# Bursts of products of a zero column on TensorE, and new orders on every engine

## The diff under test

A buffer `still` of two bfloat16 columns is set to zero by VectorE at the head of its list. A new function `keep_warm` issues four matmuls on it: a stationary 128x128 and a moving 128x512, both the zero column repeated, written to a PSUM bank that the next user of the bank overwrites. Its first argument is only a number of the burst. Twenty bursts stand in TensorE's list: four ahead of the first tile, and sixteen between the call that turns the attention output of the last slot but one (`turn_out(18)`) and the list's end, the last three of them behind the last `down`. Beside this the order of the calls is another one on every engine and on the queue that issues the DMAs, and with it the PSUM bank of nearly every product. No other call is added or taken away.

```diff
--- before.py
+++ after.py
@@ -189,6 +189,7 @@
         half_neg = sb("half_neg", [P, BW], F32)
         eps = sb("eps", [P, BW], F32)
         zero = sb("zero", [P, 2, HEADS], F32)
+        still = sb("still", [P, 2], BF16)
         spare = sb("spare", [1, MOMENTS + 1], F32)
 
 
@@ -408,115 +409,115 @@
                 sp.dma_start(o_dram[t * P:t * P + n, :], res[0:n, t % RS, :]).then_inc(S[f"out{t % RS}"], 16)
 
             load_tok(0)
+            load_tok(2)
             load_first(0)
             load_tok(1)
             load_first(1)
-            load_tok(2)
             load_first(2)
             load_x(1)
...
+            def keep_warm(i, b):
+
+                pe.wait_ge(S["still_set"], 1)
+                for _ in range(4):
+                    mm(bank[b][:, :], still[:, 0:1].to_broadcast([P, P]), still[:, 0:1].to_broadcast([P, 512]), start=True, stop=True)
 
...
-            embed_direct(0, 0)
-            embed_direct(1, 1)
-            embed_direct(2, 2)
-            embed_high(3, 3)
-            embed_high(4, 4)
-            embed_low(3, 3)
-            embed_low(4, 4)
-            embed_high(5, 5)
-            embed_low(5, 5)
...
+            keep_warm(0, 0)
+            keep_warm(3, 1)
+            keep_warm(1, 2)
+            keep_warm(2, 3)
+            embed_direct(0, 4)
+            embed_direct(1, 5)
+            embed_direct(2, 6)
+            embed_high(3, 7)
+            embed_low(3, 7)
+            embed_high(4, 0)
+            embed_low(4, 0)
+            embed_high(5, 1)
+            embed_high(6, 2)
+            turn_ln1(0, 3)
+            embed_low(5, 1)
             pe.wait_ge(S["h_ready"], 1)
...
+            pe.wait_ge(S["prod_ready"], 46)
+            up(24, 0, 0, 1)
             pe.wait_ge(S["sg_ready"], 47)
+            keep_warm(6, 7)
             pe.wait_ge(S["sg_ready"], 48)
+            up(24, 1, 2, 4)
+            pe.wait_ge(S["prod_ready"], 47)
+            down(20, 6)
             pe.wait_ge(S["dn_read"], 20)
+            keep_warm(15, 3)
             pe.wait_ge(S["prod_ready"], 48)
+            down(21, 5)
+            keep_warm(4, 7)
             pe.wait_ge(S["sg_ready"], 49)
+            keep_warm(7, 0)
+            pe.wait_ge(S["sg_ready"], 50)
+            down(22, 2)
+            pe.wait_ge(S["dn_read"], 21)
+            down(23, 6)
+            pe.wait_ge(S["prod_ready"], 49)
+            keep_warm(14, 1)
             down(24, 3)
+            pe.wait_ge(S["prod_ready"], 50)
+            keep_warm(10, 4)
+            keep_warm(9, 7)
+            keep_warm(16, 0)
...
+
+            def fill_still():
+
+                dve.memset(still[:, :], 0.0).then_inc(S["still_set"], 1)
 
...
-            keep_h(0, 0)
+            fill_still()
             w_low(0)
+            keep_h(0, 4)
+            keep_h(1, 5)
             stats1(0)
             w_low(1)
             x_low(3)
+            keep_h(2, 6)
```

More of the change, by code:

```diff
@@ new lines, in _ @@
+            turn_ln1(9, 0)
+            pe.wait_ge(S["rest_ready"], 4)
+            score(0, 1, 7)
+            embed_low(12, 5)
+            pe.wait_ge(S["h_ready"], 12)
+            score(0, 2, 1)
+            pe.wait_ge(S["s_read"], 1)
+            score(0, 3, 2)
+            pe.wait_ge(S["ln1t_ready"], 10)
+            score(0, 4, 0)
+            pe.wait_ge(S["s_read"], 2)
+            project_qk(4, 7)
+            pe.wait_ge(S["s_read"], 3)
+            score(0, 5, 1)
+            pe.wait_ge(S["s_read"], 4)
@@ new lines, in _ @@
+            score(1, 0, 2)
+            pe.wait_ge(S["s_read"], 5)
+            score(1, 1, 0)
+            pe.wait_ge(S["s_read"], 6)
+            score(2, 0, 1)
+            pe.wait_ge(S["h_ready"], 13)
+            turn_shifts(0, 5)
+            pe.wait_ge(S["s_read"], 7)
+            score(2, 1, 2)
+            pe.wait_ge(S["s_read"], 8)
+            score(2, 2, 0)
+            pe.wait_ge(S["sh_read"], 1)
+            score(2, 3, 5)
+            pe.wait_ge(S["gv_ready"], 1)
+            score(2, 4, 3)
@@ new lines, in _ @@
+            pe.wait_ge(S["s_read"], 9)
+            turn_shifts(1, 1)
+            embed_low(13, 4)
+            pe.wait_ge(S["sh_read"], 2)
+            embed_high(14, 1)
+            pe.wait_ge(S["s_read"], 10)
+            scores_t(0, 0, 2)
+            pe.wait_ge(S["h_ready"], 14)
+            scores_t(0, 1, 4)
+            pe.wait_ge(S["s_read"], 11)
+            score(2, 5, 0)
+            pe.wait_ge(S["s_read"], 12)
+            project_qk(5, 5)
+            pe.wait_ge(S["s_read"], 13)
+            scores_t(0, 2, 3)
@@ new lines, in _ @@
+            score(4, 3, 0)
+            pe.wait_ge(S["aot_ready"], 2)
+            compress(1, 2)
+            pe.wait_ge(S["rest_ready"], 7)
+            turn_heads(2, 4)
+            pe.wait_ge(S["s_read"], 22)
+            scores_t(3, 0, 6)
+            scores_t(3, 1, 3)
+            pe.wait_ge(S["s_read"], 23)
+            score(4, 4, 5)
+            pe.wait_ge(S["s_read"], 24)
+            project_out(0, 0)
+            pe.wait_ge(S["exp_ready"], 17)
+            score(4, 5, 6)
+            project_out(1, 4)
@@ new lines, in _ @@
+            pe.wait_ge(S["prod_ready"], 10)
+            scores_t(8, 0, 1)
+            pe.wait_ge(S["exp_ready"], 44)
+            weigh(7, 5)
+            pe.wait_ge(S["s_read"], 49)
+            score(9, 4, 3)
+            pe.wait_ge(S["s_read"], 50)
+            score(9, 5, 0)
+            pe.wait_ge(S["ln1t_ready"], 15)
+            scores_t(8, 1, 2)
+            turn_out(7, 5)
+            pe.wait_ge(S["exp_ready"], 45)
+            project_out(6, 1)
+            pe.wait_ge(S["s_read"], 51)
@@ new lines, in _ @@
+            scores_t(8, 2, 3)
+            pe.wait_ge(S["s_read"], 52)
+            scores_t(8, 3, 0)
+            pe.wait_ge(S["exp_ready"], 46)
+            turn_heads(7, 2)
+            turn_z(5, 5)
+            pe.wait_ge(S["pr_ready"], 7)
+            turn_ln1(15, 1)
+            pe.wait_ge(S["exp_ready"], 47)
+            turn_shifts(9, 3)
+            project_out(7, 2)
+            pe.wait_ge(S["sh_read"], 10)
+            project_out(8, 3)
+            pe.wait_ge(S["exp_ready"], 48)
+            scores_t(8, 4, 0)
@@ new lines, in _ @@
+            pe.wait_ge(S["zt_ready"], 6)
+            scores_t(8, 5, 5)
+            pe.wait_ge(S["pr_ready"], 8)
+            down(3, 2)
+            pe.wait_ge(S["pr_ready"], 9)
+            pe.wait_ge(S["exp_ready"], 49)
+            up(5, 0, 3, 0)
+            pe.wait_ge(S["exp_ready"], 50)
+            weigh(8, 5)
+            pe.wait_ge(S["ln1t_ready"], 16)
+            pe.wait_ge(S["dn_read"], 4)
+            up(5, 1, 1, 2)
+            pe.wait_ge(S["h_ready"], 18)
+            embed_high(20, 4)
@@ new lines, in _ @@
+            pe.wait_ge(S["sg_ready"], 11)
+            scores_t(9, 0, 3)
+            pe.wait_ge(S["ot_ready"], 9)
+            scores_t(9, 1, 5)
+            pe.wait_ge(S["prod_ready"], 11)
+            scores_t(9, 2, 0)
+            pe.wait_ge(S["sg_ready"], 12)
+            project_qk(8, 1)
+            pe.wait_ge(S["prod_ready"], 12)
+            scores_t(9, 3, 2)
+            pe.wait_ge(S["exp_ready"], 51)
+            project_v(4, 3)
+            pe.wait_ge(S["exp_ready"], 52)
+            scores_t(9, 4, 5)
@@ new lines, in _ @@
+            pe.wait_ge(S["exp_ready"], 53)
+            scores_t(9, 5, 0)
+            embed_low(19, 6)
+            pe.wait_ge(S["exp_ready"], 54)
+            down(4, 2)
+            pe.wait_ge(S["exp_ready"], 55)
+            turn_out(8, 5)
+            pe.wait_ge(S["exp_ready"], 56)
+            weigh(9, 0)
+            pe.wait_ge(S["v_ready"], 5)
+            project_qk(9, 3)
+            pe.wait_ge(S["rest_ready"], 9)
+            turn_out(9, 1)
+            embed_low(20, 4)
+            pe.wait_ge(S["dn_read"], 5)
@@ new lines, in _ @@
+            turn_heads(8, 2)
+            turn_ln1(16, 5)
+            turn_heads(9, 0)
+            turn_ln1(17, 1)
+            pe.wait_ge(S["h_ready"], 19)
+            project_out(9, 7)
+            turn_z(6, 2)
+            pe.wait_ge(S["ln1t_ready"], 17)
+            project_out(10, 5)
+            project_out(11, 0)
+            pe.wait_ge(S["rest_ready"], 10)
+            turn_z(7, 3)
+            pe.wait_ge(S["pr_ready"], 10)
+            up(6, 0, 2, 7)
+            pe.wait_ge(S["ln1t_ready"], 18)
@@ new lines, in _ @@
+            turn_ln1(18, 1)
+            pe.wait_ge(S["pr_ready"], 11)
+            pe.wait_ge(S["pr_ready"], 12)
+            up(6, 1, 5, 0)
+            compress(2, 1)
+            pe.wait_ge(S["sg_ready"], 13)
+            down(5, 2)
+            pe.wait_ge(S["sg_ready"], 14)
+            project_global(2, 5)
+            pe.wait_ge(S["prod_ready"], 13)
+            pe.wait_ge(S["prod_ready"], 14)
+            up(7, 0, 7, 0)
+            project_qk(10, 1)
+            pe.wait_ge(S["dn_read"], 6)
@@ new lines, in _ @@
+            pe.wait_ge(S["prod_ready"], 21)
+            down(7, 5)
+            pe.wait_ge(S["prod_ready"], 22)
+            score(12, 2, 7)
```

(318 more changed lines are left out.)

2842 lines of the change are left out of this document (1197 added, 1645 removed).

## What the kernel has to compute

```python
h = patchify(img) @ W.T + b                        # 196 tokens of 256 an image
ln = layernorm(h)
local = causal_attn(ln[..., :128]) @ w_lproj + b_lproj          # 8 heads of 16
c = ln.reshape(B, 49, 4 * 256) @ w_comp + b_comp                # 4 tokens to 1
glob = repeat(causal_attn(c[..., 128:]) @ w_gproj + b_gproj, 4)
g = softmax(concat(local, glob) @ w_gate + b_gate)
h = h + concat(g[0] * local, g[1] * glob)
z = quant(layernorm(h))
prod = silu(z @ quant_w(w_gate).T) * (z @ quant_w(w_up).T)      # 1024 wide
out = h + quant(prod) @ quant_w(w_down).T
```

## The kernel as it stood

| | |
|---|---|
| time, median of 3 runs | 344.48 us (342.14 to 362.57) |
| time of the profiled execution | 342.75 us |
| its span, slowest core | 341.0 us (338.2 to 341.0) |
| PE (TensorE) busy | 301.7 us, 88% |
| DVE (VectorE) busy | 265.8 us, 78% |
| ACT (ScalarE) busy | 242.5 us, 71% |
| POOL (GpSimd) busy | 228.7 us, 67% |
| mean granted TensorE clock, by core | 0.966 to 0.976 |

### One profiled run, no edit

One profiled execution on the slowest core, in us unless ns is written; L12 is line 12 of the kernel. 1 busy time (PEld: TensorE's weight loads), 2 busy tenths in 40 slices (PEclk: granted clock), 3 DMA queues, 4 the chain that ended last, 5 costly groups with the idle time before them and its releaser, 6 DMA issues. The chain is left out here.

```text
span 341.0 us, 9111 instructions; the slowest of 8 cores (338.2 to 341.0 us)
## 1 busy us (share of the span) xinstructions
PE 301.7 (88%) x3070; PEld 231.0 (68%) x3070; DVE 265.8 (78%) x706; ACT 242.5 (71%) x494; POOL 228.7 (67%) x459
## 2 busy tenths in 40 slices
PE   3999997799899999998999999999999998782954
PEld 1788886688688578686886777888666775440433
DVE  0456893696688999797789998766999998799790
ACT  2227752128376999999888879875779899896772
POOL 6036999588878485498878668687737718377223
PEclk9999999799999999999999999999999999797897
DMA  6589796833932452159553862263362232223252
GB/s 170 168 275 285 221 202 165 161 46 111 159 62 68 119 117 69 27 130 158 123 64 91 127 129 68 33 121 89 80 121 50 50 47 49 40 55 62 77 124 86
DMA packets 57744, 37.53 MB, mean 110 GB/s; under 512 B 37106, under 2 KB 53858, under 8 KB 57314
## 3 DMA queue, kind: packets, MB, share of 16 engines
q1 hardware_dynamic: 57698, 36.95, 49.8%
HBM read 15.02 MB, written 3.21 MB: 53 GB/s over the span
## 5 line engine op out<-in xcount | busy, mean ns | idle before, releaser
L2615 DVE TENSOR_REDUCE nmax<-bank 68x2 f32<-68x392 f32 (+2 forms) x104 | 59.0, 590 | 7.4 <-PE bank L708 4.4
L833 PE MATMUL bank<-w_up,zt 128*128 128x512 bf16 (+1 forms) x200 | 51.7, 396 | 4.3 <-ACT zt L2031 3.4
L1976 ACT ACTIVATE pt<-bank 128x392 f32<-128x392 f32 (+2 forms) x112 | 46.7, 472 | 8.3 <-PE bank L748 5.3
L2042 ACT ACTIVATE sg<-bank,au 128x512 f32<-128x512 f32 (+1 forms) x50 | 33.3, 688 | 8.8 <-PE bank L833 8.3
L2489 DVE TENSOR_TENSOR prod<-bank,sg 128x512 f32<-128x512 f32 (+1 forms) x50 | 33.5, 682 | 4.8 <-ACT sg L2042 4.6
L3331 POOL TENSOR_SCALAR_AFFINE_SELECT pt<-pt 128x1024 f32<-128x1024 f32 (+1 forms) x32 | 29.3, 930 | 9.8 <-ACT pt L1976 9.6
L833 PEld LDWEIGHTS bank<-w_up,zt 128*128 128x128 bf16 (+1 forms) x200 | 18.5, 101 | 24.9 <-issue 4.9
L3347 POOL TENSOR_TENSOR x_lo<-xt,x_hi 128x768 fp32r<-128x768 f32 (+1 forms) x18 | 33.0, 1833 | 3.2 <-ACT x_hi L1888 3.2
L610 PE MATMUL bank<-w_hi,x_hi 128*128 128x256 f32 (+1 forms) x132 | 34.8, 299 | 0.0
L3373 POOL TENSOR_TENSOR res<-res,h 128x256 f32<-128x256 f32 (+1 forms) x25 | 18.5, 745 | 22.9 <-ACT res L2061 22.9
L613 PE MATMUL bank<-w_lo,x_hi 128*128 128x256 f32 (+1 forms) x132 | 33.2, 287 | 0.0
(11 more groups left out here) (168 smaller groups left out, 865.0 us busy)
## 6 DMA issues: line engine op xcount, KB each, us to landing
xt<-in_x SPq DMA_DIRECT2D x23, 384.0 KB, 5.5
ks<-part SPq DMA_DIRECT2D x48, 98.0 KB, 3.7
qs<-part SPq DMA_DIRECT2D x48, 98.0 KB, 3.3
out<-res SPq DMA_DIRECT2D x24, 128.0 KB, 1.9
gqs<-gpart SPq DMA_DIRECT2D x24, 49.0 KB, 2.3
gks<-gpart SPq DMA_DIRECT2D x24, 49.0 KB, 2.6
prod<-in_ffn_gate SPq DMA_DIRECT2D x1, 1024.0 KB, 7.5
pr_room<-in_ffn_up SPq DMA_DIRECT2D x1, 1024.0 KB, 8.8
```

The source lines that it names most:

```text
L833: m = mm(bank[b][0:n, :], zt[:, t % 2, k, 0:n], w_up[:, k, c:c + HALF], start=(k == 0), stop=(k == 1))
L1976: act.activation(dst, src, ACT.Exp, scale=HD ** -0.5).then_inc(S["exp_ready"], 1)
L2042: act.activation(sg[0:n, half, :], bank[b][0:n, :], ACT.Silu, scale=au[0:n, s, 0, i:i + 1]).then_inc(S["sg_ready"], 1)
L2615: dve.tensor_reduce(o, i, AX_X, ALU.max, negate=True).then_inc(S["s_read"], 1)
```

## Forecast, written ahead of the run

TensorE was taken as the limit in the middle, waits for loads and a fallen clock as losses at the ends; 0.5 + 2.3 - 0.5 + 1.5, about 4 us off 343.5, gave 339.5 us, between 334 and 345.

## Timing with the edit

Run time went down by 1.6%.

The changed kernel took 338.54 us (median of 4 runs, 337.37 to 338.94). Its time is 0.9843 of that of the kernel before, with a 95% interval of 0.9813 to 0.9874: 1.6% faster, 5.4 us of 343.5. The median of the kernel before stands at 353.52 us beside it only because two of its now four runs (362.57 and 368.05 us) were disturbed; the ratio leaves them out, and so does all that follows.

A forecast was written before the change was run, and what follows sets the result against it.

The forecast's parts named there:

- 2.3 us to the end bursts: End of the kernel: of some 3 to 4 us of lost clock, 2 to 2.5 us counted as won, 2.3 in the sum.
- 0.5 to the start bursts: Start: about 1 us of faster records on the path to the first tile; GpSimd and loads limit next, so 0.5 us.
- 1.5 to the new orders: The new orders of calls, counted as 1.5 us won, with no place in the kernel named for it.
- charged 0.5 for bursts in the way: End: sixteen bursts of about 0.95 us are 15 us, nearly all in waits; 0.5 us charged for those starting late.
- the lost clock at the end: End: TensorE idles, the clock falls, then 5 us busy hold 3.4 us of work: 1.6 us lost, plus 1.4 in `down`.
- a granted clock of 0.67 and two `down` calls at 3.48 us: End: clock at 0.67 after TensorE idles; `down` of two tiles took 3.48 us against 1.05 for one before, another 1.4 us.
- VectorE is busy beside most of this: End: VectorE is busy 4.76 of 5 us beside the lost clock, so only 2 to 2.5 us counted of 3 to 4.
- near 0.29 us a record instead of 0.52: Start: first records behind the last load should run near 0.29 us; three or four, about 1 us, lie on the path.
- Tenths of a microsecond at most, and it can lose more: Middle: TensorE is the limit, busy 49.22 of 50 us; a new order wins back tenths at most, and can lose more.

## Looking back

### Why the prediction was right in the time and wrong in its parts

The forecast was 339.5 us, 4 us below 343.5, in a range of 334 to 345; measured were 338.54 us, 5.4 us less than the kernel before by the ratio, 0.9843. The direction and the time came out. The split did not: the forecast gave 2.3 us to the end bursts, 0.5 to the start bursts, 1.5 to the new orders, and charged 0.5 for bursts in the way. That the time came so near is luck in part: the orders gave 2.0 us more than counted, and the end bursts at least 1.7 us less.

**The main cause is the new orders.** With all twenty bursts taken out, the changed kernel still took 340.40 us, a ratio of 0.9897: 3.5 of the 5.4 us. From the start of the activation that writes the last attention output to the end (called the end stretch below, median of the cores) it needed 44.4 us, where the kernel before needs 47.9 and the full change 43.8. The forecast's 1.5 us for the orders is the term that was most mis-sized.

**The step that failed: the lost clock at the end was put down to the bursts alone.** The forecast read a granted clock of 0.67 and two `down` calls at 3.48 us, and took the bursts to be what would win this back. In the old orders they do: the kernel before with twenty bursts put in, four at the start and sixteen at the end, has an end stretch of 45.65 us, 2.25 us less, with the clock at 1.00 there. So the 2.3 us were right for the kernel that the trace showed. But the changed kernel never has that end. Its orders alone shorten TensorE's longest wait there from 5.5 to 3.3 us and keep VectorE fed. The clock still falls, to 0.50 in the worst window without bursts, but it costs little: the end bursts take the end stretch from 44.4 to 43.8 us where the start bursts are left out, and from 43.5 to 43.8 us where they are in. Two terms had been added that overlap.

**What the orders did at the end.** From the last attention output to the last reciprocal of a product's scale, the kernel before took 38.3 us on most cores, of which VectorE was busy for 34.1 and idle for 4.2; the changed kernel took 34.15, busy 32.05, idle 2.1. What follows takes 9.6 us in both. So half of the gain is busy time of VectorE, half is idle time. Most of that busy time was no work: an operation on three columns lasted 1.89 us in place of 0.17 while GpSimd ran a row of two-input operations. The remaining 0.3 us may only be moved, as the stretch holds 92 instructions of VectorE instead of 96. With two calls of VectorE's list moved in the kernel before, and nothing else, the operation took 0.17 us and the end stretch fell by 1.8 us, to 46.1. The forecast had this place in view ("VectorE is busy beside most of this", 4.76 us of 5), but took busy to mean needed. The other half of the 3.5 us that the orders win there is not traced to calls.

The Trainium skill, "SBUF — State Buffer", section "Who interferes with whom", says that VectorE and GpSimd share a pair of ports, that a `tensor_scalar` can be of the kind that needs it, and that the later one then fully blocks until the other's instruction is through. The trace agrees that VectorE is held; here it was held for the rest of one GpSimd instruction and through three more, and ended 0.04 us after the last. That the port is the cause is argued from this, from the moved calls, and from a cast that takes 1.13 us in place of 0.41 where it comes to stand beside the row instead; it isn't shown by a counter.

**The start: the records sped up as forecast, the size is within the noise.** The forecast was near 0.29 us a record instead of 0.52 behind the bursts, and 0.5 us in the end. The records took 0.28 us, queries and keys began 0.9 to 1.2 us sooner with the start bursts than without, and the time was 0.5 to 0.6 us lower, less than the intervals can tell apart. The slow records were eight and not four on the slowest core; the second four, in the kernel before:

```profile
8.02 2.08 PE L599 MATMUL bank<-pt,xt 128*128 128x256 f32 x4 [1.23 <-DMA xt<-in_x]
```

The Trainium skill, "TensorE: Matmul & The Clock Gate", section "What's actually happening", has it that "the default state is throttled, and activity releases the throttle". The trace agrees: of the sixteen burst products five take 2.03 us in the window to 3 us and seven take 1.34 us in the one from 5 us on, and the first real records behind them take 0.28 us each.

The gain in the time need not come from the clock alone: in both runs without the start bursts TensorE also stood still for 0.7 to 3.4 us at about 75 us on all eight cores, with them for at most 1.7 us. The runs don't tell the two apart.

**The charge for bursts in the way.** The forecast was half a microsecond, for bursts at the end, and none at the start. At the start the bursts didn't fit in the wait: on every core the first real product starts where they end, at 5.8 to 7.1 us, against 5.0 to 6.5 us in the new orders without bursts; the faster records more than pay for it, as the three direct tiles are done at 15.9 against 17.1 us (mean of the cores). At the end one burst is in the way, the one ahead of the last `down`. VectorE's cast is done at 330.35 us and the `down` starts at 330.81 us, behind the burst:

```profile
330.06 0.29 DVE L2792 CAST ptt<-pti 128x512 bf16<-128x512 int16 x1 [1.23 <-DMA pti<-p]
329.85 1.03 PE L607 MATMUL bank<-still 128*128 128x512 bf16 x4
330.81 1.06 PE L848 MATMUL bank<-w_dn,ptt 128*64 128x256 bf16 x8
```

This distance is 0.43 to 0.49 us on all eight cores; with the end bursts left out it is 0.14 to 0.16 us on seven of eight. That is the 0.3 us by which the end stretch is longer with them, 43.8 us in place of 43.5. The three bursts behind the last `down` cost nothing, though they are TensorE's last work: from the end of GpSimd's last operation to the end of the span it is 2.4 to 2.6 us with them and without.

**The middle.** "Tenths of a microsecond at most, and it can lose more" was right in its second half. Without bursts the new orders have queries and keys 2.8 us sooner than the kernel before (31.0 against 33.8 us, mean of the cores), and the last attention output at 291.6 us, against 291.3: all of it is given back on the way. In part this is the granted clock at 75 to 85 us, which fell on six of the eight cores of that run, and the standstill of TensorE just ahead of it, 0.8 to 3.4 us on all eight; the rest is not traced. The cores of the changed kernel that kept it ended at 328.0 to 329.2 us, those that didn't at 331.7 to 335.7. With the loads of two input tiles issued some 12 us later the changed kernel took 336.68 us, a ratio of 0.9772, whose interval, 0.9706 to 0.9837, overlaps that of the changed kernel; the clock still fell there on four cores.

### What to carry to other kernels

Read the cause of a low clock before paying against it: if TensorE cools in one wait of 5 us, first ask what that wait ends on, since here the new orders, which shorten the wait, won 3.5 us at the end, and filler products in the old orders 2.25 us. Filler costs something where it can still be running when a real call gets ready, 0.3 us here. Don't add up the gains of two changes that act on the same wait; run each alone, with and without the other. And a tiny operation with a long record, on VectorE beside a row of GpSimd operations, is a place where moving a call can pay.

### What was not expected of the hardware

- A 128x3 `tensor_scalar` in float32 took 1.75 to 1.89 us on all eight cores of the kernel before, at the same place each time, and 0.17 us once it was issued before GpSimd's row of operations began.
- Behind 4.72 us of waiting at the start, TensorE ran at half its speed while the records gave a granted clock of 1.00: four records took 2.07 us in the kernel before and 1.13 us behind the bursts. The start's clock has to be read from durations.
- In the midst of a run of 64 small products TensorE stood still for 0.6 to 1.7 us with nothing in the profile that released it, on six of the eight cores of the changed kernel and at the same place; on the slowest the DMA engines were full, and nearly 7 us at half the clock followed. With the sixteen products of the start bursts left out, the standstill moved to a later product of the computation, so that it stood behind the 582nd or 583rd product of the list in either case. That the program itself arrives late there fits this, but isn't shown, and the link to the clock is open.
